# Rows' maxima of the attention scores kept in a PSUM bank instead of SBUF

**Profiler page.** The page is one execution under the profiler, slowest core; times in us unless marked ns, Lnnn a source line. Parts: engine busy times, 40 slices in busy tenths (PEclk is TensorE's granted clock), DMA queues, the critical chain, the costliest instruction groups (busy, mean ns, idle before and its releaser), DMA issues.

```text
span 915.4 us, 27840 instructions
## 1 busy us (share of the span) xinstructions
PE 736.5 (80%) x10036; PEld 613.6 (67%) x10049; DVE 597.7 (65%) x1567; ACT 388.0 (42%) x907; POOL 334.5 (37%) x372
## 2 busy tenths in 40 slices
PE   7999999997778996788877868841999999999600
PEld 4767776675767883666665656631999999999600
DVE  4658987787876666576898797774444445544333
ACT  2444454443547660444433534432445554444200
POOL 0223445444631223366456666565000000000175
PEclk8999999999899999898997787765999999999955
DMA  4241232222244653233333333304111111110144
GB/s 149 71 138 57 63 94 71 71 82 83 81 151 147 189 169 104 87 119 99 118 105 119 90 114 114 120 35 160 61 48 46 46 52 52 46 46 24 36 144 132
DMA packets 50630, 85.37 MB, mean 93 GB/s; under 512 B 7920, under 2 KB 37744, under 8 KB 50288
## 3 DMA queue, kind: packets, MB, share of 16 engines
q1 hardware_dynamic: 40304, 55.34, 19.7%
q0 software_dynamic: 9664, 28.32, 9.2%
q10 hardware_dynamic: 576, 0.52, 0.2%
HBM read 55.84 MB, written 28.31 MB: 92 GB/s over the span
## 4 chain that ended last, share of the span: by engine, by line
PE 42%; DVE 17%; POOL 17%; issue 12%; DMA 9%; ACT 2%; SPq 1%; POOLq 0%; DVEq 0%; ACTq 0%
PE bank L1549 15%; PE bank L1574 12%; POOL arena L537 4%; POOL xg L562 4%; POOL work L626 3%; DVE work L861 3%; DMA x<-in_x 3%; DMA work<-in_slab 3%; PE bank L1537 2%; POOL rstd L530 2%; PE bank L1273 2%; DVE work L880 2%; POOL work L545 2%; PE bank L1298 1%; PE bank L1362 1%
## 5 line engine op out<-in xcount | busy, mean ns | idle before, releaser
L1549 PE MATMUL bank<-work,arena 128*128 128x128 bf16 x2496 | 198.9, 220 | 0.0
L1574 PE MATMUL bank<-arena,work 128*128 x1104 | 178.3, 273 | 1.9 <-DVE work L1231 1.2
L1549 PEld LDWEIGHTS bank<-work,arena 128*128 x2496 | 167.4, 99 | 6.1
L569 POOL DMA_DIRECT2D y<-work x44 | 31.7, 720 | 285.0 <-DVE work L1197 218.2
L530 POOL TENSOR_TENSOR rstd<-vareps,mhalf 128x1 f32<-128x1 f32 x64 | 38.9, 609 | 209.3 <-DVE vareps L844 209.3
L861 DVE TENSOR_REDUCE work<-bank 128x4 f32<-128x512 f32 x128 | 79.4, 682 | 41.4 <-PE bank L1305 21.5
L715 ACT ACTIVATE arena<-work 128x384 bf16<-128x384 f32 (+1 forms) x64 | 50.9, 795 | 116.7 <-DMA work<-in_slab 116.6
L537 POOL TENSOR_TENSOR arena<-work,arena 128x384 bf16<-128x384 f32 (+1 forms) x64 | 98.0, 1539 | 0.7
L1574 PEld LDWEIGHTS bank<-arena,work 128*128 128x128 bf16 x1104 | 92.8, 98 | 7.6 <-issue 2.7
L811 ACT ACTIVATE work<-bank,b 128x128 f32<-128x128 f32 x160 | 45.9, 368 | 111.0 <-PE bank L1549 111.0
L1231 DVE TENSOR_TENSOR work<-work 128x1024 bf16<-128x1024 f32 x40 | 49.0, 1226 | 63.0 <-ACT work L817 63.0
(11 more groups left out here) (157 smaller groups left out, 1479.1 us busy)
## 6 DMA issues: line engine op xcount, KB each, us to landing
work<-in_slab SPq DMA_DIRECT2D x32, 512.0 KB, 4.4
work<-xg SPq DMA_DIRECT2D x88, 128.0 KB, 2.0
y<-work POOLq DMA_DIRECT2D x44, 256.0 KB, 2.5
work<-in_slab SPq DMA_DIRECT2D x32, 192.0 KB, 2.7
xg<-zeros SPq DMA_DIRECT2D x36, 128.0 KB, 2.6
work<-in_ctxT SPq DMA_DIRECT2D x32, 128.0 KB, 3.7
x<-in_x SPq DMA_DIRECT2D x16, 128.0 KB, 2.9
wat<-in_wat SPq DMA_DIRECT2D x8, 256.0 KB, 4.8
```

The source lines that it names most:

```text
L1549: i = pe.matmul(to, column(w, c, e, most, P), v, start=(k == 0 and q == 0), stop=(k == KT - 1 and q == 2))
L1574: i = pe.matmul(bank[6 + j.par][:, 0:D], a, column(w, c, e, most, D), start=(k == 0 and q == 0), stop=(k == nk - 1 and q == 2))
```

**Starting point.**

- median of 3 runs: 914.34 us (914.15 to 916.9)
- profiled execution: 917.06 us; its span 915.4 us
- attention of layer 0: 21 to 247 us: DVE busy 174.21, PE 206.31, POOL 92.78 us
- experts of layer 0: 247 to 371 us
- attention of layer 1: 371 to 600 us: DVE busy 184.66, PE 178.91, POOL 133.23 us
- end of layer 1's attention, its experts: 600 to 915 us
- busy in the whole span: PE 736.5 us (80%), DVE 597.7 (65%), ACT 388.0 (42%), POOL 334.5 (37%)
- chain that ended last, by engine: PE 42%, DVE 17%, POOL 17%, issue 12%, DMA 9%, ACT 2%

**Computes.**

```
h = layernorm(x)
q, k, v = h @ Wq + bq, ctx @ Wk + bk, ctx @ Wv + bv          # 16 heads of 16
s = q . k / 4; s = masked(s)                                  # layer 0 causal; layer 1 by a row mask
p = softmax(s, axis=keys)
x = x + tanh(g_xattn) * (concat(p @ v) @ Wo + bo)
x = x + tanh(g_ffn) * top2_experts(layernorm(x))              # layer 0 also a shared expert
```

**Patch.**

`rowmax` becomes a view of the first 16 columns of `bank[0]`. The reductions read the scores from PSUM as before and now write PSUM too; L865 and L867 read PSUM. Since the first 16 columns of `bank[0]` hold scores until the first reduction has read them, the second reduction waits for the first one. And since `score_turned` overwrites `bank[0]`, it waits until L867 has read the maxima (`ml_ok`) instead of until the reductions are done (`mx_ok`). The order of the instructions on every engine stays as it was; lines behind the second piece of the diff are two numbers higher.

```diff
--- before.py
+++ after.py
@@ -276,7 +276,7 @@
         ctxT = [part(KT * P) for _ in range(2)]
         oT = part(KT * P)
         rsum = part(D)
-        rowmax = part(H).rearrange("p (i c) -> p i c", i=4)
+        rowmax = bank[0][:, 0:H].rearrange("p (i c) -> p i c", i=4)
         mT, mrow = (part(P // 2).bitcast(BF16) for _ in range(2))
         ygot = [part(D) for _ in range(2)]
         xr = part(D)
@@ -858,6 +858,8 @@
                 n = t.plus(T * L)
                 for i in range(4):
                     need(dve, pe_s, 4 * n.v + i + 1)
+                    if i == 1:
+                        need(dve, mx_ok, 4 * n.v + 1)
                     dve.tensor_reduce(rowmax[:, i, :], bank[i][:].rearrange("p (c t) -> p c t", c=GH), AX.X, ALU.max).then_inc(mx_ok, 1)
                 to = mrow.rearrange("p (i c) -> p i c", i=4)
                 need(dve, mx_ok, 4 * n.v + 4)
@@ -1314,7 +1316,7 @@
 
             def score_turned(L, t):
                 n = t.plus(T * L)
-                need(pe, mx_ok, 4 * n.v + 4)
+                need(pe, ml_ok, n.v + 1)
                 for c in range(GH):
                     for i in range(4):
                         pe.matmul(bank[i][:, c * P:(c + 1) * P], kbd[t.par][strip(i), c // 2, c % 2, :],
```

**After the run.** The kernel now needs 1.1% less time.

| | before | after |
|---|---|---|
| median, 19 runs of each | 914.34 us (908.98 to 918.93) | 906.89 us (897.98 to 912.81) |
| ratio after to before, 95% interval | | 0.9894 (0.9868 to 0.992) |
| profiled execution, its span | 917.06, 915.4 us | 902.84, 901.1 us |

The ratio is a gain of 9.7 us (7.3 to 12.1) of 914.34. Ratios leave out runs in a slower state (here the three slowest runs with the change), which medians keep, so the medians lie only 7.5 us apart. The profiled execution of the changed kernel is 4 us quicker than its median and that of the kernel before 2.7 us slower, so the two profiles lie further apart than the medians; sizes are taken from ratios where they have them.

A forecast was written before the change was run, and what follows sets the result against it. Layer 1's attention was taken as bound by DVE, 81% busy, with small SBUF-only instructions held by POOL. 7.5 + 3.8 + 0.4 - 1.9 - 1.3 = 8.5 us off the median 914.34 gave 905.8 us, range 897 to 915.

The forecast's parts named there:

- Term 4: Second reduction of each tile waits for the first: 0.12 us a tile, 1.9 us lost in layer 1, nothing in layer 0.
- Term 7: In layer 1's `choose`, half a spell more of DVE instructions held by POOL: 1.3 us lost.
- Terms 1 and 2: Layer 1's attention, freed holds of L865 and L867: on the chain 7.5 us (share 0.85), off it 3.8 us (share 0.4).
- Term 3: Layer 0: of 5.4 us of freed holds only 0.4 us gained, the rest hidden by the load of x.
- Term 5: Maxima in PSUM instead of SBUF: readers and write cost nothing more; bounds for the write 8.9 us either way in layer 1.
- Term 6: PE's L1320 now waits for L867's semaphore, as L1313 ahead of it already does: costs nothing.
- The slab path: Rival: ACT's copy is late behind each freed hold, only half of term 1 comes through: 2.5 us, 911.8 us; chance 0.15.
- all of it came back: Rival: DVE is layer 1's only bound and all freed holds return: 16.8 us, 897.5 us; chance 0.10.
- The holds in `choose`: Rival: holds move into `choose` behind L889, up to 2.6 us a tile; six new spells give 920.1 us; chance 0.06.
- the change does what it says: Its opposite was a rival: holds stem from the bf16 result in SBUF and stay, wait added, 916.2 us; chance 0.06.
- The two readers in all 32 tiles: Sign of being right: L865 and L867 take 0.17 to 0.25 us in all 32 tiles.
- PE's shorter wait: Sign of being right: PE's wait at the transpose L1313 gets shorter; no size given.

The follow-up runs named there:

- the pair with the extra instruction: Changed kernel plus one unused small DVE instruction per tile, reading SBUF or PSUM; against the kernel before: 920.34 us (1.0083) from SBUF, 906.32 us (0.9921) from PSUM.
- Layer 1 alone: Kernel before with maxima in PSUM and the added wait in layer 1 only, layer 0's maxima in SBUF: 904.08 us, ratio 0.9875.
- the kernel with the wait alone: Kernel before with only the added wait of the second reduction for the first, maxima still in SBUF: 916.87 us, ratio 1.0035.
- the kernel with layer 0 alone: Kernel before with maxima in PSUM and the added wait in layer 0 only, layer 1's maxima in SBUF: 915.82 us, ratio 1.0012.
- the one with the extra instruction out of PSUM: Changed kernel plus one unused small DVE instruction per tile that reads the maxima in PSUM: 906.32 us, ratio 0.9921 to the kernel before.
- the own banks: Changed kernel with each reduction's maxima in its own bank, without the added wait: 900.54 us (0.9862 to the kernel before), second time 901.21 us (0.9832).

**Why the prediction was right.**

It said 905.8 us, 8.5 us less, range 897 to 915; measured were 906.89 us and 9.7 us less by the ratio. Its mechanism holds, as the pair with the extra instruction shows. That the sum comes so close is partly luck: terms 4 and 7 were to cost 1.9 + 1.3 = 3.2 us together, and the runs put 3.2 us on the first (0.5 to 5.8) and nothing on the second.

*Terms 1 and 2, the freed holds of layer 1: probably too small.* They were to bring 7.5 + 3.8 = 11.3 of 18.3 us, 62%. Layer 1 alone gained 11.4 us net of the wait; with the 3.2 us of the kernel with the wait alone, 14.6 of 18.3 us came back, 80%. The same sum from the changed kernel's two gains, 9.7 and 7.9 us, gives 12.9 and 11.1, and with the intervals of the gain and of the wait all three take in 11.3, so the change itself doesn't show the share to be wrong. The extra instruction speaks against it: 86%, and 14.0 us between the medians, where 62% of its 14.2 us would be 8.8. The share of 0.4 for the holds off the chain is the likelier error, since 0.85 on the chain leaves little above it; the runs do not measure the two apart. The argument for so small a share, that ACT's copy would be late next, was half true: that wait did grow, by 9.0 us, but the one at the transpose fell by 20.0. PE was also busy 10 us less in layer 1, at a granted clock of 0.92 instead of 0.86, and the prediction had no term for that. In the kernel with layer 1 alone nearly the whole difference is of this kind (busy 158.87 us, idle 47.4 against 48.1). Part of the gain does come without the clock: layer 1 has a clock of 0.89 and 165 us of PE's busy time both in the kernel with layer 0 alone, which keeps 16.4 us of the readers' holds there, and in the one with the extra instruction out of PSUM, and the second is 4.6 us shorter. How much of the rest is the clock's doing was not separated.

*Term 3, layer 0: not contradicted.* 5.4 us were freed there, 0.4 was counted, and layer 0 alone shows no gain (at most 1.1 us, with the wait in it). That the load of x is what hides it was argued and not tried.

*Term 4, the added wait: too small.* It was worked out as the end of one reduction plus the 0.04 us that L865 starts behind the reductions: 0.12 us, 1.9 in all. On DVE it measures 0.20 us, 3.2 in all. What failed is the step that took L865's 0.04 us for the price of a wait. The chain of waits of the changed kernel shows what lies between the end of a tile's first reduction and the start of its second:

```profile
420.16 0.03 issue
420.19 0.02 DVEq L90
420.21 0.04 issue
420.25 0.12 DVE bank L863
```

DVEq L90 is the added wait, an instruction of its own in DVE's queue, which starts 0.04 us after the first reduction's end; the second reduction starts 0.065 us later. That makes 0.10 us in place of 0.04, in all 32 tiles. The first reduction also takes 0.70 us and not 0.681 (it is the longest of the four before the change too, 0.69), and 0.70 + 0.10 - 0.60 = 0.20. By the rule quoted there from the Trainium skill, "VectorE: DVE Perf Modes", section "The DRAIN you can't avoid", the wait would have been free; these reductions start 0.61 us apart without it and 0.80 with it, so here the rule doesn't hold.

*Term 5, PSUM instead of SBUF: right.* Readers at 174 to 175 ns out of either memory. The write costs 690 against 682 ns with the same wait and the maxima in SBUF, 8 ns x 64 = 0.5 us at most in layer 1, far inside the bound of 8.9. By an estimate from the figures of the Trainium skill, "VectorE: DVE Perf Modes", section "The TRN2 errata", a PSUM reader would have taken some 65 ns more; no reader here does. (The sum by that rule is 905.8 + 2.1 = 907.9, not 907.8.)

*Term 6, PE's renamed wait: right.* The 1024 matmuls of `score_turned` (L1322 now) show no idle time in front of them that ended with DVE; PE waits at the transpose ahead of them, as before.

*Term 7, new holds in `choose`: did not come.* Two lines of `choose` in layer 1 that were not shown before:

```profile
L950 DVE TENSOR_TENSOR choice<-choice 128x16 f32<-128x16 f32 x11 | 3.9, 359 | 0.4
L965 DVE TENSOR_TENSOR choice<-choice 128x32 f32<-128x32 f32 x4 | 3.4, 842 | 0.0
```

With the earlier trace rows they lose (359 - 170) x 11 + (842 - 170) x 4 + 4.8 + 2.6 = 12.2 us. The same four lines after:

```profile
L952 DVE TENSOR_TENSOR choice<-choice 128x16 f32<-128x16 f32 x11 | 9.3, 843 | 0.4
L955 DVE TENSOR_TENSOR choice<-choice,cf 128x16 f32<-128x16 f32 x11 | 1.9, 175 | 0.4
L967 DVE TENSOR_TENSOR choice<-choice 128x32 f32<-128x32 f32 x4 | 4.1, 1030 | 0.0
L972 DVE TENSOR_SCALAR row<-choice 128x4 f32<-128x4 f32 x4 | 0.6, 162 | 0.0
```

They lose (843 - 170) x 11 + (1030 - 170) x 4 = 10.8 us, with nothing left on the other two. The spells moved from line to line, as the prediction had it, but did not grow, so 1.3 us were counted for nothing. They can grow: with the wait alone L952 is busy 12.1 us in layer 1, against 3.9 of L950 above. One of those that remain, in the timelines of DVE and POOL:

```profile
442.97 0.42 DVE L891 TENSOR_TENSOR x<-bank,x 128x256 f32<-128x256 f32 x1 [2.36 <-PE bank L1365]
443.51 3.46 DVE L952 TENSOR_TENSOR choice<-choice 128x16 f32<-128x16 f32 x1
...
442.70 4.23 POOL L537 TENSOR_TENSOR arena<-work,arena 128x1024 bf16<-128x1024 f32 x2
```

L952 has both operands in SBUF and ends at 446.97, POOL's second subtraction at 446.93. L891, with one operand in PSUM, runs beside it undisturbed. Some 10 us of such holds are left in layer 1.

*The rivals.* The slab path took part of the gain, in PE's longer wait for ACT's copy, but the 2.5 us that it would have left lie below the interval's 7.3. Not all of it came back: 16.8 us lie above the interval's 12.1. The holds in `choose` grew in no profile of the changed kernel, and the change does what it says.

*What was to show it.* The two readers in all 32 tiles and PE's shorter wait came as said. Layer 1's stretch fell by 13.2 us where 7 to 10 were given, or by 8.9 us against the unchanged layer 1 of the kernel with layer 0 alone, so the pair of profiles doesn't decide whether that sign failed. The step from the first to the second reduction is 0.80 us where 0.72 was given.

**What to carry to other kernels.**

Where VectorE's small instructions show means far above their median while GpSimd runs a long SBUF operation, look in the two timelines for ends that coincide; a PSUM operand for such an instruction removed the hold here for 8 ns on the writing side. Put what several instructions write into places that none of them still has to read: a wait between VectorE's own instructions, made to share one bank, cost 0.20 us of VectorE's time a tile, and the version with four banks instead of one did without it and was the fastest. A stretch of a single profile moved by 4 us where none of VectorE's instructions had changed, so sizes are better taken from many runs. Before a freed stall is discounted as hidden, ask whether the same engine is the one that others wait for next.

**What the runs showed of the hardware.**

*The same wait, two clocks.* In the shared expert behind layer 0's attention PE runs 24 matmuls after a wait of 2.97 us for DVE. In the kernel with the change in layer 1 alone they take 1.50 us, in the timeline of PE:

```profile
260.16 1.50 PE L1418 MATMUL bank<-arena 128*128 128x128 bf16 x24 [2.97 <-DVE work L977]
```

In the changed kernel, behind the same wait:

```profile
257.15 2.72 PE L1418 MATMUL bank<-arena 128*128 128x128 bf16 x24 [2.96 <-DVE work L977]
```

The table of busy time over the two tiles that start there, for the changed kernel and then for the own banks:

```profile
257.00:263.50 6.50, 6.35 (x56) 6.00 (x57) 2.21 (x7) 1.13 (x3) 0.00 (x0) 0.53 0.42 124
```

```profile
255.80:259.40 3.60, 3.59 (x57) 3.48 (x58) 2.07 (x6) 1.05 (x4) 0.00 (x0) 1.00 0.44 135
```

The granted clock is 0.53, about the lower of its two levels (1.2 GHz), in one and 1.00 in the other, and costs 6.50 - 3.60 = 2.9 us. Both profiles of the changed kernel show it, and the one with layer 0 alone in part (2.41 us for the 24 matmuls); in the others the clock stayed up. It is a part of the 4.5 us that the changed kernel gives back between the two attentions, but not the only source of such a loss: with the change in layer 1 alone the clock stayed up here, and the time between is 166.3 us all the same. Why the same pause ends at one clock here and at another there stays open, and so does the rest of those 4.5 us.

*A write into PSUM is nearly free.* A reduction of 512 elements per partition takes 690 ns with its four results in PSUM and 682 with them in SBUF, and an instruction that gathers 16 values out of four banks takes the same 174 ns as out of one.
